# Both expert FFNs of a Macaron block on Trainium2: software pipeline two groups deep instead of three

## Chip, cores and metric

The kernel runs on one core of one Trainium2 chip. The metric is device microseconds (us) of one execution. Engines are named as in the profile: PE is TensorE's matmuls, PEld its weight loads, DVE VectorE, ACT ScalarE, POOL GpSimd, SP SyncE. A timeline row "start, us" gives the start in the span and the length.

## What is computed

Input x is 8 x 256 x 256 in float32, that is 2048 tokens of 256 channels. The block is FFN, attention, FFN, each with a layernorm ahead and a residual:

```
x = x + 0.5 * ffn(layernorm(x))
x = x + attention(layernorm(x))
x = x + 0.5 * ffn(layernorm(x))

ffn: shared = (silu(g_s) * y_s) @ w_shared_down,  y_s, g_s = split(x @ w_shared_up)
     scores = sigmoid(x @ w_gate); top 6 of 64 experts, weights normalised
     expert e takes its first 128 tokens (capacity 128); tokens past that are dropped
     up = x_disp @ w_up[e]  (256 -> 64);  h = silu(g) * v  (32 values)
     out = h @ w_down[e]    (32 -> 256);  routed = weighted sum of a token's 6 outputs
     return shared + routed
```

The attention has 16 heads of 16 channels, causal, mixed with a read from 4 memory matrices.

## The kernel before

One program holds the whole block: `moe(0)`, `attention_()`, `moe(1)` on each of five engines, written out by hand, each engine in its own order, tied by counting semaphores. Nothing is scheduled by a planner; an instruction that waits holds back all that is written behind it on its engine.

**The 64 experts are taken four at a time, as 16 groups.** Group g = 2i + u uses the buffers numbered u (g even or odd): `xg[u]` (rows of the group's tokens, 128 slots x 4 experts), `xdT[u]` (those rows transposed), bank 2+u (first product), `eg[u]`, `wg[u]`, `hbig[u]` and `hT[u]` (the hidden values and their transpose), `ysb[u]` (outputs). I write the work on a group by letters:

- T(g), `turn_rows`, line 1461: 8 PE transposes of `xg` into banks 0 and 1. It waits for the group's rows and for the copies out of banks 0 and 1 of the group before. It raises `t0_psum` and `t1_psum`.
- xd(g), `copy_xd`: ACT (line 693) copies bank 0, DVE (line 1023) bank 1 into `xdT[u]`. DVE first takes the reciprocals of the routing weights (line 1020, `meta_ready`), and in the second FFN works out where the outputs go (lines 1012 to 1016, `idx_ready`).
- U(g), `up`, line 1470: 16 PE matmuls, first product into bank 2+u.
- h(g): ACT's tanh (`tanh_up`, line 702), then five DVE instructions (`hidden`, lines 1031 and 1034). The four last write `hbig[u]`; their tile is shown as comb.
- TH(g), `turn_hidden`, line 1477: 4 PE transposes of `hbig[u]` into bank 4. It waits for h(g).
- hT(g), `copy_hT`, line 697: ACT copies bank 4.
- D(g), `down`, line 1487: 8 matmul instructions in the trace, second product into banks 5 and 6. It waits for hT(g) and for the output copies of g-1.
- y(g), `copy_y`: ACT (line 711) and DVE (line 1048) copy banks 5 and 6 into `ysb[u]`.

A step `estep(i, u)` of each engine for group g does, before the change, PE: T(g+3), TH(g), U(g+2), D(g). ACT: xd(g+3), hT(g), tanh(g+2), y(g). DVE: xd(g+3), h(g+2), y(g). Ahead of the first step stand T(0), T(1), U(0), T(2), U(1). The last three steps leave out what there is no group for.

**Rows come in and outputs go out differently in the two FFNs.** In the first, POOL gathers the rows (line 508): four indirect DMAs G(g) a group, one an expert, in order. G(g) for g from 2 waits until T(g-2) and the reciprocals of g-2 are done, since it writes the same `xg[u]`. SP stores the outputs of each group (line 352) after y(g). After the last gather POOL waits for all stores and starts the attention's first fetches of outputs (line 522). In the second FFN, SP loads the rows of a group (line 357), again behind T(g-2). POOL scatters the outputs, S(g), four indirect DMAs a group (line 549): the first waits for ACT's half of y(g), the third for DVE's. y(g) waits until S(g-2) has landed. When all is scattered, SP loads the table `ytab` back tile by tile (line 370) and DVE adds it to X (lines 1081 to 1084), then X is stored.

Ahead of each FFN's first group PE runs throwaway matmuls (`warm_up`, line 1325), 24 in the first and 10 in the second.

Of the kernel before, what the change touches and what calls it, by code (L numbers as in the profile page):

```python
# [39 lines left out]
NG = E // EG  # L40
# [60 lines left out]
def program(nc, x_in, w_tok, w_shared_down, w_up, w_down, w_q, w_k, w_v, w_o, memories, norms, gate, thirds, out, table, xtab, yslot, ytab):  # L101
    ctx = ExitStack()
    with ctx:
# [499 lines left out]
        def _(act):  # L603
# [5 lines left out]
            def moe(f):  # L609
# [79 lines left out]
                def copy_xd(i, u):  # L689
                    if not (isinstance(i, int) and 2 * i + u < 2 and not f):  # L690
                        act.wait_ge(up_psum, 2 * i + u + NG * f - 1)
                    act.wait_ge(t0_psum, 2 * i + u + NG * f + 1)
                    a.activation(xdT[u][:, 0, :], bank[0][:], ACT.Copy).then_inc(xd0_ready, 1)  # L693

                def copy_hT(i, u):
                    act.wait_ge(hT_psum, 2 * i + u + NG * f + 1)
                    a.activation(hT[u][:], bank[4][:], ACT.Copy, scale=0.25).then_inc(hT_ready, 1)

                def tanh_up(i, u):
                    act.wait_ge(up_psum, 2 * i + u + NG * f + 1)  # L700
                    v = bank[2 + u][:, 0:EG * 2 * H].rearrange("p (e h) -> p e h", e=EG)
                    a.activation(eg[u][:], v[:, :, 0:H], ACT.Tanh, scale=0.5).then_inc(eg_ready, 1)

                def copy_y(i, u):
                    act.wait_ge(y_psum, 2 * i + u + NG * f + 1)
                    if not (isinstance(i, int) and i == 0):
                        if f:
                            act.wait_ge(yA_out[u], i * 32)
                        else:
                            act.wait_ge(y_stored[u], i * 16)  # L710
                    a.activation(ysb[u][:, 0:2, :], bank[5][:].rearrange("p (e c) -> p e c", e=2), ACT.Copy)\  # L711
                     .then_inc(ya_ready, 1)

                def estep(i, u, rows_=True, ups=True):
                    if rows_:
                        copy_xd(i + 1 + u, 1 - u)
                    copy_hT(i, u)
                    if ups:
                        tanh_up(i + 1, u)
                    copy_y(i, u)  # L720

                copy_xd(0, 0)
                copy_xd(0, 1)
                tanh_up(0, 0)
                copy_xd(1, 0)
                tanh_up(0, 1)
                estep(0, 0)
                estep(0, 1)
                estep(1, 0)
                with act.Fori(1, NG // 2 - 2) as i:  # L730
                    estep(i, 1)
                    estep(i + 1, 0)
                estep(NG // 2 - 2, 1, rows_=False)
                estep(NG // 2 - 1, 0, rows_=False, ups=False)
                estep(NG // 2 - 1, 1, rows_=False, ups=False)
                if not f:
                    copy_shared()
# [125 lines left out]
        def _(dve):  # L863
            v = nc.vector
            own = Own(dve, dve_own)
# [49 lines left out]
            def moe(f):  # L915
# [90 lines left out]
                def copy_xd(i, u):  # L1006
                    gi = 2 * i + u
                    if not (isinstance(i, int) and gi < 2 and not f):
                        dve.wait_ge(h_ready, gi + NG * f - 1)
                    if f:  # L1010
                        dve.wait_ge(slots_loaded[u], i * 16 + 16)
                        own.link(v.tensor_tensor(higher[:], xg[u][:, :, C + E:C + E + TOPK],
                                                 own_key[:, bass.ds(EG * gi, EG), :].to_broadcast([P, EG, TOPK]), ALU.is_gt))
                        own.link(v.reduce_sum(rank[:], higher[:], AX.X))
                        own.link(v.tensor_tensor(rank[:], rank[:], xg[u][:, :, ROW - 1], ALU.add))
                        v.tensor_tensor(IDX[:, bass.ds(EG * gi, EG)], rank[:], own_slot[:, bass.ds(EG * gi, EG)], ALU.max)\  # L1016
                         .then_inc(idx_ready, 1)
                    else:
                        dve.wait_ge(rows_gathered[u], i * (16 * EG) + 16 * EG)
                    v.reciprocal(wg[u][:], xg[u][:].rearrange("p e c -> p (e c)")[:, bass.ds(EG * gi + C, EG, ROW + 1)])\  # L1020
                     .then_inc(meta_ready, 1)
                    dve.wait_ge(t1_psum, 2 * i + u + NG * f + 1)
                    v.tensor_copy(xdT[u][:, 1, :], bank[1][:]).then_inc(xd1_ready, 1)

                def hidden(i, u):
                    gi = 2 * i + u
                    dve.wait_ge(meta_ready, gi + NG * f + 1)
                    up = bank[2 + u][:, 0:EG * 2 * H].rearrange("p (e h) -> p e h", e=EG)
                    dve.wait_ge(eg_ready, gi + NG * f + 1)

                    own.link(v.scalar_tensor_tensor(eg[u][:], eg[u][:], 1.0, up[:, :, 0:H], ALU.add, ALU.mult))

                    for e in range(EG):
                        last = v.scalar_tensor_tensor(hbig[u][:, e * P + e * H:e * P + e * H + H], eg[u][:, e, :],
                                                      wg[u][:, e:e + 1], up[:, e, H:],
                                                      ALU.mult, ALU.mult)
                        if e < EG - 1:
                            own.mark(last)
                    last.then_inc(h_ready, 1)
# [9 lines left out]

                def estep(i, u, rows_=True, ups=True):  # L1050
                    if rows_:
                        copy_xd(i + 1 + u, 1 - u)
                    if ups:
                        hidden(i + 1, u)
                    copy_y(i, u)

                copy_xd(0, 0)
                copy_xd(0, 1)
                hidden(0, 0)
                copy_xd(1, 0)  # L1060
                hidden(0, 1)
                estep(0, 0)
                estep(0, 1)
                estep(1, 0)
                with own.loop(1, NG // 2 - 2, 14 if f else 8) as i:
                    estep(i, 1)
                    estep(i + 1, 0)
                estep(NG // 2 - 2, 1, rows_=False)
                estep(NG // 2 - 1, 0, rows_=False, ups=False)
                estep(NG // 2 - 1, 1, rows_=False, ups=False)  # L1070


# [243 lines left out]
        def _(pe):  # L1316
# [11 lines left out]
            def moe(f):  # L1328
# [121 lines left out]
                def turn_rows(i, u):  # L1450
                    gi = 2 * i + u
                    if f:
                        pe.wait_ge(slots_loaded[u], i * 16 + 16)
                    else:
                        pe.wait_ge(rows_gathered[u], i * (16 * EG) + 16 * EG)
                    if f or not isinstance(i, int) or i > 0 or u > 0:
                        pe.wait_ge(xd0_ready, gi + NG * f)
                        pe.wait_ge(xd1_ready, gi + NG * f)
                    for c, sem_ in enumerate((t0_psum, t1_psum)):
                        for e in range(EG):  # L1460
                            last = m.transpose(bank[c][:, P * e:P * e + P], xg[u][:, e, P * c:P * c + P], ident[:])  # L1461
                        last.then_inc(sem_, 1)

                def up(i, u):
                    gi = 2 * i + u
                    pe.wait_ge(xd0_ready, gi + NG * f + 1)
                    pe.wait_ge(xd1_ready, gi + NG * f + 1)
                    for e in range(EG):
                        for c in range(CC):
                            last = m.matmul(bank[2 + u][:, 2 * H * e:2 * H * e + 2 * H], xdT[u][:, c, P * e:P * e + P],  # L1470
                                            wup[:, c, EG * gi + e, :], start=(c == 0), stop=(c == CC - 1))
                    last.then_inc(up_psum, 1)
# [18 lines left out]
                def estep(i, u, rows_=True, ups=True):  # L1491

                    if rows_:
                        turn_rows(i + 1 + u, 1 - u)
                    turn_hidden(i, u)
                    if ups:
                        up(i + 1, u)
                    down(i, u)

                if f:  # L1500
# [3 lines left out]
                turn_rows(0, 0)  # L1504
                turn_rows(0, 1)
                up(0, 0)
                turn_rows(1, 0)
                up(0, 1)
                estep(0, 0)
                with pe.Fori(0, NG // 2 - 2) as i:  # L1510
                    estep(i, 1)
                    estep(i + 1, 0)
                estep(NG // 2 - 2, 1, rows_=False)
                estep(NG // 2 - 1, 0, rows_=False, ups=False)
                estep(NG // 2 - 1, 1, rows_=False, ups=False)
                if not f:
                    shared_all()
# [296 lines left out]
```

## Time and profile before

| what | us |
|---|---|
| three timed runs: lowest, median, highest | 742.98, 744.62, 747.91 |
| profiled execution, its own time | 740.88 |
| its span, first to last instruction | 738.7 |
| PE busy in the span | 540.1 (73%) |
| DVE busy | 440.2 (60%) |
| POOL busy | 340.3 (46%) |
| ACT busy | 292.3 (40%) |

The profile is of one execution, and its times are positions in the 738.7 us span. The experts of the first FFN run from 74 to 167 us, those of the second from 599 to 687 us. Busy time says little here: what counts in each stretch is which engine has no gaps, and what the others wait for. Where PE starts work without a wait, I take the start of its weight loads (PEld) as its place in time.

### The profile page before, as it was taken

The page shows a single profiled execution, that of the slowest core. Times are in us where ns is not written, and L with a number is a line of the kernel's source. Part 1 is how long each engine was busy: PE and PEld are TensorE (multiplying, and loading weights), DVE is VectorE, ACT ScalarE, POOL GpSimd, SP SyncE. Part 2 cuts the span into 40 slices and gives each one's busy share as a digit, 9 for nine tenths or more (in the row PEclk, how much of TensorE's full clock was granted, in tenths as well). Part 3 has the DMA queues.
Part 4 walks back from the last instruction along what each step waited for, and adds up shares of the span by engine and source line. Part 5 has one row for each costly group of instructions (what it writes and reads, how often), then busy time and mean ns, then how long its engine had stood idle before and what let it go on. Part 6 is the DMA issues. An engine that isn't in the chain of part 4 may idle for free.

```text
span 738.7 us, 11995 instructions
## 1 busy us (share of the span) xinstructions
PE 540.1 (73%) x3727; PEld 413.3 (56%) x3761; DVE 440.2 (60%) x1387; ACT 292.3 (40%) x681; POOL 340.3 (46%) x386
## 2 busy tenths in 40 slices
PE   4565799994336988989899898999876069998100
PEld 3463789883225564756557475666544049987000
DVE  5865244534356576777868677677564036664098
ACT  3553134431115464646546464655541013433000
POOL 5102777705544606046555661423347705777500
PEclk9977599997667999999999999999995579999655
DMA  9981477743297878376786848171113366783398
GB/s 353 376 278 55 131 214 228 236 149 102 73 257 194 236 240 196 118 149 228 174 233 165 237 150 172 55 173 56 65 58 117 131 185 199 247 240 110 128 421 332
DMA packets 81210, 137.76 MB, mean 187 GB/s; under 512 B 9296, under 2 KB 64912, under 8 KB 80784
## 3 DMA queue, kind: packets, MB, share of 16 engines
q1 hardware_dynamic: 65808, 89.61, 41.0%
q0 software_dynamic: 15360, 47.65, 20.2%
q8 instruction: 20, 0.33, 0.2%
q14 instruction: 22, 0.18, 0.1%
HBM read 69.77 MB, written 67.45 MB: 186 GB/s over the span
## 4 chain that ended last, share of the span: by engine, by line
PE 47%; DVE 21%; POOL 13%; issue 7%; DMA 6%; ACT 5%; POOLq 0%; ACTq 0%; SPq 0%; DVEq 0%
PE bank L1682 8%; PE bank L1487 7%; PE bank L1470 7%; POOL table L486 5%; POOL comb L522 4%; PE bank L1551 4%; PE bank L1461 4%; PE bank L1538 4%; PE bank L1348 3%; PE bank L1528 2%; DVE negmax L1106 2%; POOL ytab L549 2%; PE bank L1635 2%; DMA comb<-yslot,slot 2%; DVE comb L1091 2%
## 5 line engine op out<-in xcount | busy, mean ns | idle before, releaser
L746 ACT ACTIVATE Pr<-bank,negmax 128x128 f32<-128x128 f32 (+1 forms) x256 | 90.6, 422 | 152.0 <-DVE negmax L1106 151.9
L522 POOL DMA_INDIRECT comb<-yslot,slot x96 | 93.0, 969 | 51.3 <-issue 28.2
L486 POOL DMA_INDIRECT table<-xg,slot x84 | 84.8, 1010 | 48.1 <-issue 28.5
L508 POOL DMA_INDIRECT xg<-xtab,IDX x64 | 61.3, 958 | 64.6 <-DVE IDX L1003 45.4
L549 POOL DMA_INDIRECT ytab<-ysb,IDX x64 | 62.2, 972 | 41.7 <-DVE IDX L1016 22.8
L1106 DVE TENSOR_REDUCE negmax<-bank 128x2 f32<-128x512 f32 (+1 forms) x96 | 65.8, 686 | 21.6 <-PE bank L1531 15.3
L1538 PE MATMUL bank<-ident,Pr 128*128 128x128 f32 x384 | 60.4, 281 | 22.9 <-ACT Pr L746 21.4
L1487 PE MATMUL bank<-wdn,comb 128*128 (+1 forms) x256 | 62.4, 387 | 6.4 <-DVE ysb L1048 5.0
L1682 PE MATMUL bank<-mems,rest_sigma 128*128 128x512 f32 x128 | 63.5, 620 | 2.5 <-ACT V L773 2.4
L1470 PE MATMUL bank<-wup,xdT 128*128 (+1 forms) x512 | 63.9, 281 | 0.0
L1470 PEld LDWEIGHTS bank<-wup,xdT 128*128 128x128 f32 x512 | 63.1, 201 | 0.0
L1538 PEld LDWEIGHTS bank<-ident,Pr 128*128 128x128 f32 x384 | 46.4, 147 | 28.4 <-ACT Pr L746 26.3
L795 ACT ACTIVATE PT<-bank 128x512 f32<-128x512 f32 x96 | 58.3, 607 | 0.3 <-PE bank L1538 0.3
L1551 PE MATMUL bank<-PT,V 128*32 128x128 f32 x768 | 54.5, 283 | 0.0
L1487 PEld LDWEIGHTS bank<-wdn,comb 128*128 128x128 f32 x256 | 46.2, 190 | 12.4 <-issue 4.2
L1551 PEld LDWEIGHTS bank<-PT,V 128*32 128x32 f32 x768 | 28.6, 109 | 40.5 <-issue 30.2
L528 POOL TENSOR_TENSOR rstd<-ve,minus_half 128x2 f32<-128x2 f32 x8 | 5.7, 718 | 90.6 <-DVE ve L881 90.6
L1461 PE MATMUL bank<-ident,xg 128*128 128x128 f32 x256 | 37.6, 295 | 8.9 <-DMA xg<-xtab,IDX 6.3
L711 ACT ACTIVATE ysb<-bank 128x512 f32<-128x512 f32 x32 | 19.1, 598 | 55.7 <-PE bank L1487 55.7
L1461 PEld LDWEIGHTS bank<-ident,xg 128*128 128x128 f32 x256 | 31.9, 153 | 15.6 <-issue 8.3
L1048 DVE COPY ysb<-bank 128x512 f32<-128x512 f32 x32 | 22.1, 692 | 29.7 <-PE bank L1487 14.9
L693 ACT ACTIVATE xdT<-bank 128x512 f32<-128x512 f32 x32 | 19.0, 595 | 50.1 <-PE bank L1461 50.0
(280 smaller groups left out, 1057.7 us busy)
## 6 DMA issues: line engine op xcount, KB each, us to landing
ytab<-zrow SPq DMA_DIRECT2D x16, 768.0 KB
table<-zrow SPq DMA_DIRECT2D x8, 1316.0 KB
xg<-table SPq DMA_DIRECT2D x16, 658.0 KB
yslot<-ysb SPq DMA_DIRECT2D x16, 512.0 KB, 3.6
thirds<-part SPq DMA_DIRECT2D x48, 128.0 KB, 2.2
rows<-thirds SPq DMA_DIRECT2D x48, 128.0 KB, 4.5
rows<-ytab SPq DMA_DIRECT2D x8, 768.0 KB, 9.1
wup<-w_up SPq DMA_DIRECT2D x1, 4096.0 KB, 18.5
```

Source lines behind the costliest of these rows:

```text
L486: g.indirect_dma_start(out=table[:, :], out_offset=bass.IndirectOffsetOnAxis(slot[:, t, k:k + 1], 0), in_=rows_, in_offset=None).then_inc( ...
L508: g.indirect_dma_start(out=xg[gi % 2][:, e, 0:C + E], out_offset=None, in_=xtab[:, :], in_offset=bass.IndirectOffsetOnAxis(IDX[:, n:n + 1] ...
L522: g.indirect_dma_start(out=comb[:, t, k, :], out_offset=None, in_=yslot[:, :], in_offset=bass.IndirectOffsetOnAxis(slot[:, 2 * b + t, k:k ...
L549: g.indirect_dma_start(out=ytab[:, :], out_offset=bass.IndirectOffsetOnAxis(IDX[:, n:n + 1], 0), in_=ysb[gi % 2][:, e, :], in_offset=None)\
L746: last = a.activation(Pr[n % 2][:, w * i:w * i + w], bank[n % 2][:, w * i:w * i + w], ACT.Exp, bias=negmax[n % 2][:, i:i + 1])
L1106: v.tensor_reduce(negmax[n % 2][:, 0:k], bank[n % 2][:].rearrange("p (h t) -> p h t", h=k), AX.X, ALU.max, negate=True).then_inc(max_ready, 1)
L1461: last = m.transpose(bank[c][:, P * e:P * e + P], xg[u][:, e, P * c:P * c + P], ident[:])
L1470: last = m.matmul(bank[2 + u][:, 2 * H * e:2 * H * e + 2 * H], xdT[u][:, c, P * e:P * e + P], wup[:, c, EG * gi + e, :], start=(c == 0), s ...
L1487: last = m.matmul(bank[5 + e // 2][:, C * (e % 2):C * (e % 2) + C], hT[u][:, P * e:P * e + P], wdn[:, gi, :], start=True, stop=True)
L1538: last = m.transpose(bank[2 + n % 2][:, P * i:P * i + P], Pr[n % 2][:, P * i:P * i + P], ident[:])
L1551: last = m.matmul(bank[4 + t][QUAD * (h % 4):QUAD * (h % 4) + QUAD, P * (h // 4):P * (h // 4) + P], V[u][:, kb, h, :], PT[n % 2][:, P * i: ...
L1682: last = m.matmul(bank[6][:], sigma[u][:, c, P * (j // 2):P * (j // 2) + P], mems[:, c, 512 * (j % 2):512 * (j % 2) + 512], start=(c == 0) ...
```

## The change

The pipeline over groups is made one group shorter on PE, ACT and DVE alike. A step for group g is now PE: T(g+2), TH(g), U(g+1), D(g). ACT: xd(g+2), hT(g), tanh(g+1), y(g). DVE: xd(g+2), h(g+1), y(g). Ahead of the first step stand T(0), T(1), U(0). Only the last two steps leave anything out. POOL and SP keep their programs, buffers and waits; no instruction is added or taken away.

ACT:

```diff
                 def estep(i, u, rows_=True, ups=True):
                     if rows_:
-                        copy_xd(i + 1 + u, 1 - u)
+                        copy_xd(i + 1, u)
                     copy_hT(i, u)
                     if ups:
-                        tanh_up(i + 1, u)
+                        tanh_up(i + u, 1 - u)
                     copy_y(i, u)
```

DVE:

```diff
                     if rows_:
-                        copy_xd(i + 1 + u, 1 - u)
+                        copy_xd(i + 1, u)
                     if ups:
-                        hidden(i + 1, u)
+                        hidden(i + u, 1 - u)
                     copy_y(i, u)
```

PE, with the order of the whole stage:

```diff
                     if rows_:
-                        turn_rows(i + 1 + u, 1 - u)
+                        turn_rows(i + 1, u)
                     turn_hidden(i, u)
                     if ups:
-                        up(i + 1, u)
+                        up(i + u, 1 - u)
                     down(i, u)
...
                 turn_rows(0, 0)
                 turn_rows(0, 1)
                 up(0, 0)
-                turn_rows(1, 0)
-                up(0, 1)
                 estep(0, 0)
-                with pe.Fori(0, NG // 2 - 2) as i:
+                estep(0, 1)
+                with pe.Fori(1, NG // 2 - 1) as i:
+                    estep(i, 0)
                     estep(i, 1)
-                    estep(i + 1, 0)
-                estep(NG // 2 - 2, 1, rows_=False)
-                estep(NG // 2 - 1, 0, rows_=False, ups=False)
+                estep(NG // 2 - 1, 0, rows_=False)
                 estep(NG // 2 - 1, 1, rows_=False, ups=False)
```

ACT and DVE have the same edit around their steps.

## Rows read from the trace of the kernel before

**Rows 1.** Page, the chain that ended last, share of the span by engine
```profile
PE 47%; DVE 21%; POOL 13%; issue 7%; DMA 6%; ACT 5%; POOLq 0%; ACTq 0%; SPq 0%; DVEq 0%
```

**Rows 2.** One source line's instructions: POOL's gathers and scatters; durations ns min/median/max, first and last start
```profile
L508 POOL DMA_INDIRECT xg<-xtab,IDX x64: 945/949/1577, 67.1 to 146.6; - x64
...
L549 POOL DMA_INDIRECT ytab<-ysb,IDX x64: 968/972/974, 615.4 to 695.8; - x64
```

**Rows 3.** Timeline, first FFN: start, us, engine, what xcount [idle before <-releaser]
```profile
106.03 1.06 PE L1461 MATMUL bank<-ident,xg 128*128 128x128 f32 x8 [0.17 <-DMA xg<-xtab,IDX]
...
107.78 0.95 POOL L508 DMA_INDIRECT xg<-xtab,IDX  x1 [0.30 <-issue]
...
146.64 0.94 POOL L508 DMA_INDIRECT xg<-xtab,IDX  x1 [0.30 <-issue]
...
150.79 0.86 PEld L1461 LDWEIGHTS bank<-ident,xg 128*128 128x128 f32 x8 [0.32 <-issue]
```

**Rows 4.** Timeline, first FFN, one step: U, the end of h, the next TH
```profile
147.09 1.86 PEld L1470 LDWEIGHTS bank<-wup,xdT 128*128 128x128 f32 x16
...
149.84 0.72 DVE L1034 SCALAR_TENSOR_TENSOR comb<-eg,wg,bank 128x32 f32<-128x32 f32 x4
...
151.62 0.47 PEld L1477 LDWEIGHTS bank<-ident,comb 128*128 128x128 f32 x4
```

**Rows 5.** Timeline, first FFN, its first groups
```profile
85.47 0.72 DVE L1034 SCALAR_TENSOR_TENSOR comb<-eg,wg,bank 128x32 f32<-128x32 f32 x4
...
86.02 3.54 PEld L1470 LDWEIGHTS bank<-wup,xdT 128*128 128x128 f32 x16
...
89.43 1.61 PEld L1461 LDWEIGHTS bank<-ident,xg 128*128 128x128 f32 x8
...
91.03 0.87 PEld L1477 LDWEIGHTS bank<-ident,comb 128*128 128x128 f32 x4
...
92.75 0.94 POOL L508 DMA_INDIRECT xg<-xtab,IDX  x1 [0.30 <-issue]
...
93.70 1.60 PEld L1487 LDWEIGHTS bank<-wdn,comb 128*128 128x128 f32 x8
...
95.32 1.01 PEld L1461 LDWEIGHTS bank<-ident,xg 128*128 128x128 f32 x8
...
95.54 1.04 PE L1461 MATMUL bank<-ident,xg 128*128 128x128 f32 x8
```

**Rows 6.** Busy time by stretch: PE, PEld, DVE, ACT, POOL, then PEclk (granted clock)
```profile
91.00:92.00 1.00, 1.00 (x7) 1.00 (x6) 0.91 (x4) 0.29 (x1) 0.69 (x2) 0.54 0.48 133
```

**Rows 7.** Timeline, first FFN, its last groups and POOL's next work
```profile
153.84 1.60 PEld L1487 LDWEIGHTS bank<-wdn,comb 128*128 128x128 f32 x8
...
157.79 1.60 PEld L1487 LDWEIGHTS bank<-wdn,comb 128*128 128x128 f32 x8
...
160.97 1.59 PEld L1487 LDWEIGHTS bank<-wdn,comb 128*128 128x128 f32 x8 [0.97 <-ACT comb L697]
...
164.14 1.59 PEld L1487 LDWEIGHTS bank<-wdn,comb 128*128 128x128 f32 x8 [0.97 <-ACT comb L697]
...
170.84 0.97 POOL L522 DMA_INDIRECT comb<-yslot,slot  x1 [23.08 <-DMA yslot<-ysb]
```

**Rows 8.** Timeline, second FFN: its first groups, and POOL's first and last scatter
```profile
605.57 0.86 PEld L1461 LDWEIGHTS bank<-ident,xg 128*128 128x128 f32 x8 [1.35 <-DMA xg<-table]
...
608.87 0.86 PEld L1461 LDWEIGHTS bank<-ident,xg 128*128 128x128 f32 x8 [0.61 <-DMA xg<-table]
...
611.92 1.60 PEld L1487 LDWEIGHTS bank<-wdn,comb 128*128 128x128 f32 x8
...
615.35 0.97 POOL L549 DMA_INDIRECT ytab<-ysb,IDX  x1 [22.51 <-DVE IDX L1016]
...
616.75 1.60 PEld L1487 LDWEIGHTS bank<-wdn,comb 128*128 128x128 f32 x8
...
695.79 0.97 POOL L549 DMA_INDIRECT ytab<-ysb,IDX  x1 [0.31 <-issue]
```

More of the change, by code:

```diff
@@ L724, in moe @@
                 tanh_up(0, 0)
-                copy_xd(1, 0)
-                tanh_up(0, 1)
                 estep(0, 0)
                 estep(0, 1)
-                estep(1, 0)
-                with act.Fori(1, NG // 2 - 2) as i:
+                with act.Fori(1, NG // 2 - 1) as i:
+                    estep(i, 0)
                     estep(i, 1)
-                    estep(i + 1, 0)
-                estep(NG // 2 - 2, 1, rows_=False)
-                estep(NG // 2 - 1, 0, rows_=False, ups=False)
+                estep(NG // 2 - 1, 0, rows_=False)
                 estep(NG // 2 - 1, 1, rows_=False, ups=False)
@@ L1059, in moe @@
                 hidden(0, 0)
-                copy_xd(1, 0)
-                hidden(0, 1)
                 estep(0, 0)
                 estep(0, 1)
-                estep(1, 0)
-                with own.loop(1, NG // 2 - 2, 14 if f else 8) as i:
+                with own.loop(1, NG // 2 - 1, 14 if f else 8) as i:
+                    estep(i, 0)
                     estep(i, 1)
-                    estep(i + 1, 0)
-                estep(NG // 2 - 2, 1, rows_=False)
-                estep(NG // 2 - 1, 0, rows_=False, ups=False)
+                estep(NG // 2 - 1, 0, rows_=False)
                 estep(NG // 2 - 1, 1, rows_=False, ups=False)
@@ L1506, in moe @@
                 up(0, 0)
-                turn_rows(1, 0)
-                up(0, 1)
                 estep(0, 0)
-                with pe.Fori(0, NG // 2 - 2) as i:
+                estep(0, 1)
+                with pe.Fori(1, NG // 2 - 1) as i:
+                    estep(i, 0)
                     estep(i, 1)
-                    estep(i + 1, 0)
-                estep(NG // 2 - 2, 1, rows_=False)
-                estep(NG // 2 - 1, 0, rows_=False, ups=False)
+                estep(NG // 2 - 1, 0, rows_=False)
                 estep(NG // 2 - 1, 1, rows_=False, ups=False)
```

## The prediction, made before the changed kernel was built or run

> **What bounds the kernel now.** I read the page first, and on it the chain that ended last: it is PE for 47% of the span and POOL for 13% [rows 1]. In both expert stages that chain runs through PE's steps, which suggests that PE's order is the bound. The rows of POOL's two lines say otherwise, and they are what to read second [rows 2]. In the first FFN 64 gathers start between 67.1 and 146.6 us: 1.26 us each, 0.949 of it busy and 0.30 of issue between two, with no other gap. In the second, 64 scatters start between 615.4 and 695.8: 1.277 us each, again without a gap. A group is four of them: 5.01 us of gathers, 5.11 us of scatters. PE needs 4.83 us for a step (D to D, 611.92 to 616.75) [rows 8]. So both stages run at POOL's pace and PE follows 0.2 to 0.3 us a step faster, until it waits for a landing.
>
> Third, the timeline at the ends of the two streams. A stage that is one gapless stream has three parts: when the stream starts, its length, and what follows its end. The first stage starts its stream by itself (the indices) and ends with the groups still in the pipeline after the last rows land: last gather 146.64, T(15) at 150.79 [rows 3], D(12) to D(15) at 153.84, 157.79, 160.97, 164.14 [rows 7]. The second stage starts its stream when the first D is done: D(0) at 611.92, S(0) at 615.35 [rows 8]. The depth of the pipeline enters in just these two places, and in whether PE keeps up.
>
> **The change in the steady step.** No instruction is added; a step keeps T, TH, U, D and their lengths. What gets shorter is the distance from U(g+1) to TH(g+1): a whole step less. h is done 149.84 + 0.72 - 147.09 = 3.47 us after its U starts, and the next step's TH starts 4.53 us after that U [rows 4]. So the new order has 1.06 us of cover a step. ACT and DVE write their copies in the same order around it as before, so nothing new stands ahead of tanh or h. U(g+1) needs xd(g+1), copied a step earlier, as before. Cost: 0, bounds 0 to the rival below.
>
> **First FFN, the end (gain).** After T(15) the kernel before runs D(12), D(13), D(14), D(15). The new order has T(15) in the step of group 13, so three D follow. D(13) comes 3.05 us after T(15) starts, as D(12) did (150.79 to 153.84) [rows 3, 7]. D(14) has an U but no T ahead, as D(13) had: 3.95. TH(14) now comes just as h(14) is ready, which I price at 0.1. D(15) follows as D(15) did, behind ACT's two copies: 3.17. Together 10.27 against 164.14 - 150.79 = 13.35 [rows 3, 7]. Gain 3.1 us if the last rows land when they did.
>
> **First FFN, the start (loss).** They will not. G(5) waits for T(3), and T(3) moves back. PE's clock is at its lower level (1.2 GHz) here and rises at the end of 91 to 92 us, where the mean is 0.54 [rows 6]. The old order fits T(2), U(1), T(3) in before TH(0). The new one has TH(0) where U(1) stood, at 86.02, held until h(0) is done at 85.47 + 0.72 = 86.19; TH takes 0.87; U(1) takes 3.41 (86.02 to 89.43); D(0) starts at 90.5 [all rows 5]. At the full clock D takes 1.62 (93.70 to 95.32), at half 3.24; 1.4 us of it are past when the clock rises, 43%, and the rest takes 0.92. T(3) starts at 92.8 instead of 89.43, and is done 1.26 later (95.32 to 95.54 + 1.04), at 94.1 [rows 5]. G(5) started at 92.75 [rows 5]. POOL's lag behind a release is between 0.3, the gap between any two, and 0.7: G(8) started at 107.78 though T(6) was done only at 106.03 + 1.06 = 107.09, and there was no extra gap [rows 3, 5]. I take 0.6: G(5) at 94.7, 1.95 late. A gapless stream can't make that up, so the last rows land 1.95 late. Bounds of this debt: 0, if T(3) turned out early enough, to 2.95, if D(0) runs wholly at the lower clock. Later groups add nothing: T(4) done near 98.95 against G(6) due at 99.7; from then on T starts at the landing, as before. That loop is tight (last gather to T(15) is 4.15 us, so 3.76 + 4.15 + 1.1 + 0.7 = 9.7 of the 10.03 us that two groups take), but it is tight today as well [rows 2, 3].
>
> Net of the first FFN: 3.1 - 1.95 = 1.1 us (0.1 to 3.1). Behind it POOL's fetches start once the last store has landed, at 170.84 after 23 us of idleness [rows 7], and the attention's start hangs on those, so the 1.1 us is passed on.
>
> **Second FFN, the start (gain).** PE waits for loads: T(2) starts at 605.57 when its rows land. The old order then runs U(1), waits again, T(3) at 608.87, TH(0), U(2), D(0) at 611.92. The new one goes from T(2) straight to TH(0), U(1), D(0). From T to D with TH and U between is 3.05 (608.87 to 611.92), so D(0) starts at 608.62: 3.30 earlier [rows 8]. The clock is up by then. S(0) followed D(0) by 3.43 us and starts at 612.05. D(1) comes 4.83 later at 613.45, its copy 3.4 us after that at the latest, 616.9; S(1) is due at 612.05 + 5.11 = 617.16. The stream stays gapless, and the last scatter moves from 695.79 to 692.5 [rows 8]. The end of the stage does not matter, as D(15) is over long before its scatters. Nothing behind the last scatter changes. Gain 3.3 us (bounds 2.5, if PE's lead of 0.3 us is spent on one late load or landing, to 3.5).
>
> **Sum.** 1.1 + 3.3 = 4.4 us. Profiled execution: 740.88 - 4.4 = 736.5 us. The median of the runs shown is 3.74 above that execution, and I carry the difference over: 744.62 - 4.4 = 740.2 us.
>
> **Rivals.**
> *No debt at the start (738.2 us, 14%).* The first FFN gives its whole 3.1 us, 6.4 in all. For it: POOL's lag is inferred, and PE's clock may rise earlier under another mix. Against: PE's own work ahead of T(3) is a TH and a D longer, whatever the lag.
> *The first FFN gives nothing (741.3 us, 16%).* The debt is 3.1 or the tight loop adds to it. For it: the 0.3 us of slack a round.
> *The hidden product comes too late (747.4 us, 5%).* Place: TH(g+1) on PE, held by DVE's h(g+1). If DVE's two copies (0.69 us each) came ahead of h, it would be done at 3.47 + 1.38 = 4.85 after its U. PE, unheld, is at TH 4.34 after U, so a step is 4.83 + 0.51 = 5.34. That is 0.33 over the gathers for some 12 steps and 0.23 over the scatters for 15: 4.0 + 3.4 = 7.4 us against a gain of 4.4, so about 3 slower. It decides once h is over 1.06 us later than in rows 4. Against it: DVE's order has h ahead of y, and xd(g+2) is over by the time tanh is.
> *A gather is shut out by DVE (about 750 us, 2%).* The first of the gathers took 1577 ns against a median of 949, and no other group shows it [rows 2]. If the moved h instructions did that to one gather of each of 16 groups, the first stream would grow by 16 x 0.63 = 10 us, against 4.4 gained. Against: the median is taken beside the same h and copies. The Trainium skill (SBUF — State Buffer, section "SBUF: two separate sides") says that VectorE and GpSimd share a port pair as an exclusive lock, so that descriptors wait for some VectorE instructions; by that rule the order of DVE against POOL would matter here, and the trace so far shows it for at most one gather of 64.
> *The shorter pipeline does not reach the end (744.6 us, 8%).* The start of the scatters and of the fetches is set by something that I don't see, such as stores or clears of tables under way.
>
> **How the numbers follow.** The forecast has 55%, the rivals 14, 16, 5, 2 and 8. A measurement of this kernel can tell about 1% from no change, 7.4 us; the three runs shown spread by 4.9. The time has its own range of 738.5 to 742; with the rivals on both sides and the spread of a median it is 735.5 to 745.0, which leaves out the late hidden product, the shut-out gathers and a bit below. Faster by over 1% needs under 737.2: part of the first rival and of the spread, 10%. Slower by over 1% needs over 752: 4%. Within 1%: 86%.
>
> **What would show it.** In the changed profile: G(5) starts near 94.7 instead of 92.75, and all later gathers of 1.25 us without a gap; T(15) near 152.7; D(15) near 163.0; POOL's first fetch near 169.7. In the second FFN, T(2) to D(0) 3.05 us with no T(3) between, the first scatter 3.3 us nearer to T(2) than before, and 63 gaps of 0.30. TH should name no wait for DVE's hidden product. A gap in either stream after its first groups, or PE waiting for that product, would prove the steady step wrong; a G(5) on time would prove the debt wrong.

## The result, and the profile after

| | before | changed |
|---|---|---|
| median of 20 timed runs, us | 743.1 | 737.94 |
| lowest to highest | 736.85 to 747.91 | 732.71 to 742.87 |
| profiled execution, us | 740.88 | 736.97 |
| its span | 738.7 | 734.5 |

The ratio is 0.9933 with a 95% interval of 0.991 to 0.9956: 5.0 us less, 3.3 to 6.7. The forecast was 4.4 less. As a time it was 740.2, and 737.94 was measured: inside the range of 735.5 to 745.0, below the narrower 738.5 to 742. 1.5 us of that distance come from the starting point, as the 20 runs of the kernel before have their median at 743.1 and the three shown had 744.62. Runs of one kernel differ by 10 us, more than the change is worth, so the parts below are read from traces.

The page's chain that ended last is still led by PE, as in [rows 1], now with less of it:

```profile
PE 42%; DVE 22%; POOL 13%; issue 9%; DMA 7%; ACT 6%; SPq 0%; another core or an unknown queue 0%; POOLq 0%; ACTq 0%; DVEq 0%
```

POOL's two streams, by source line (durations min/median/max in ns, first and last start). They answer to [rows 2]:

```profile
L508 POOL DMA_INDIRECT xg<-xtab,IDX x64: 942/946/1577, 67.0 to 146.5; - x64
...
L549 POOL DMA_INDIRECT ytab<-ysb,IDX x64: 965/969/972, 611.3 to 691.5; - x64
```

The gathers fill the same place in the span. The scatters have the same length and stand 4 us earlier.

**One step**, the timeline rows that answer to [rows 4]:

```profile
146.96 1.86 PEld L1462 LDWEIGHTS bank<-wup,xdT 128*128 128x128 f32 x16
...
149.71 0.72 DVE L1030 SCALAR_TENSOR_TENSOR comb<-eg,wg,bank 128x32 f32<-128x32 f32 x4
...
151.55 0.47 PEld L1469 LDWEIGHTS bank<-ident,comb 128*128 128x128 f32 x4
```

This TH (151.55) now uses the very h that ended at 149.71 + 0.72 = 150.43, and it still does not wait: 1.12 us of cover.

**The start of the first FFN**, timeline; it answers to [rows 5]:

```profile
86.07 0.71 PEld L1469 LDWEIGHTS bank<-ident,comb 128*128 128x128 f32 x4 [0.19 <-DVE comb L1030]
86.76 2.46 PEld L1462 LDWEIGHTS bank<-wup,xdT 128*128 128x128 f32 x16
89.15 1.60 PEld L1479 LDWEIGHTS bank<-wdn,comb 128*128 128x128 f32 x8
90.77 1.01 PEld L1453 LDWEIGHTS bank<-ident,xg 128*128 128x128 f32 x8
...
92.72 0.94 POOL L508 DMA_INDIRECT xg<-xtab,IDX  x1 [0.41 <-issue]
```

TH(0) is held for h(0) as forecast. But U(1) takes 2.4 us and not 3.4, and D(0) runs wholly at the full clock. T(3) starts at 90.77, not at 92.8, and the gap ahead of G(5) is 0.41 against the usual 0.30. The windows of 1 us say why (PE, PEld, DVE, ACT, POOL, granted clock):

```profile
87.00:88.00 1.00, 1.00 (x7) 1.00 (x6) 0.01 (x1) 0.60 (x1) 0.69 (x2) 0.50 0.29 118
88.00:89.00 1.00, 1.00 (x11) 1.00 (x10) 0.00 (x0) 0.00 (x0) 0.69 (x2) 1.00 0.59 164
```

The clock is at its full level from 88 us on. In the profile that I predicted from it rose at the end of 91 to 92 [rows 6].

What held G(5) here is read on DVE (the same timeline):

```profile
91.19 0.69 DVE L1044 COPY ysb<-bank 128x512 f32<-128x512 f32 x1 [0.35 <-PE bank L1479]
...
91.80 0.17 DVE L1016 RECIPROCAL wg<-xg 128x4 f32<-128x4 f32 x1
```

G(5) waits for T(3) and for the reciprocals of group 3. In the new order these stand behind y(0), which waits for D(0); before the change they stood ahead of it. They end at 91.80 + 0.17 = 91.97, T(3) ends at 92.03, and G(5) starts at 92.72. In the profiles of this document 22 groups of gathers start late (idle time over 0.36 us where 0.30 is usual) with their start 0.75 to 0.76 us after the end of the reciprocals, while the distance from T ranges from 0.69 to 2.69. The one late group in which the reciprocals were over long before is G(5) in e3 below; it started 0.26 after T(3). So in the changed kernel the reciprocals hold G(5). They hang on D(0) as T(3) does, which is why the same figure comes out of either path.

**The end of the first FFN**, timeline; it answers to [rows 3, 7]:

```profile
146.48 0.95 POOL L508 DMA_INDIRECT xg<-xtab,IDX  x1 [0.30 <-issue]
...
150.72 0.85 PEld L1453 LDWEIGHTS bank<-ident,xg 128*128 128x128 f32 x8 [0.39 <-issue]
...
153.77 1.60 PEld L1479 LDWEIGHTS bank<-wdn,comb 128*128 128x128 f32 x8
...
157.72 1.60 PEld L1479 LDWEIGHTS bank<-wdn,comb 128*128 128x128 f32 x8
...
160.90 1.59 PEld L1479 LDWEIGHTS bank<-wdn,comb 128*128 128x128 f32 x8 [0.97 <-ACT comb L697]
...
167.60 0.96 POOL L522 DMA_INDIRECT comb<-yslot,slot  x1 [20.00 <-DMA yslot<-ysb]
```

After the last T come three D instead of four, 10.18 us from T(15) to D(15) against 13.35 before (I had 10.27).

**The second FFN**, timeline; it answers to [rows 8]:

```profile
598.29 1.59 PEld L1453 LDWEIGHTS bank<-ident,xg 128*128 128x128 f32 x8 [0.62 <-issue]
...
604.84 0.85 PEld L1453 LDWEIGHTS bank<-ident,xg 128*128 128x128 f32 x8 [1.10 <-DMA xg<-table]
...
607.89 1.60 PEld L1479 LDWEIGHTS bank<-wdn,comb 128*128 128x128 f32 x8
...
611.32 0.97 POOL L549 DMA_INDIRECT ytab<-ysb,IDX  x1 [19.23 <-DVE IDX L1012]
...
691.54 0.96 POOL L549 DMA_INDIRECT ytab<-ysb,IDX  x1 [0.30 <-issue]
```

From T(2) to D(0) it takes 3.05 us, to the first scatter 6.48; before, 9.78.

**Where the 4.2 us between the two spans are.** Cut at POOL's and PE's own starts: stream of gathers 0.1, last gather to first fetch 3.1 (24.20 to 21.12), first fetch to last scatter into the table -2.5 (421.0 to 423.5), from there to the first T -0.3, T(0) to first scatter 3.6 (16.63 to 13.03), stream of scatters 0.2. So in this pair the attention, which the change does not touch, took 2.5 us more. Most of it shows in the third of POOL's small instructions on the layernorm, after which all goes on alike:

```profile
240.90 0.71 POOL L528 TENSOR_TENSOR rstd<-ve,minus_half 128x2 f32<-128x2 f32 x1 [13.83 <-DVE ve L877]
```

and in the kernel before:

```profile
241.82 0.72 POOL L528 TENSOR_TENSOR rstd<-ve,minus_half 128x2 f32<-128x2 f32 x1 [9.27 <-DVE ve L881]
```

The lead of 3.2 us at the first fetch is 0.9 here. Whether that belongs to the change was the first thing to find out.

### The profile page after: what moved, and what is told of

It reads as the page before. It is cut to its first block, busy times and chain, and to the rows that moved or that the text cites. A ratio compares the mean times of both kernels' runs of the same rounds, so it can differ in the third digit from the quotient of the medians.

```text
span 734.5 us, 12001 instructions
## 1 busy us (share of the span) xinstructions
PE 541.1 (74%) x3727; PEld 412.1 (56%) x3761; DVE 439.9 (60%) x1387; ACT 292.3 (40%) x681; POOL 337.9 (46%) x386
## 4 chain that ended last, share of the span: by engine, by line
PE 42%; DVE 22%; POOL 13%; issue 9%; DMA 7%; ACT 6%; SPq 0%; another core or an unknown queue 0%; POOLq 0%; ACTq 0%; DVEq 0%
PE bank L1672 8%; POOL xg L508 5%; POOL table L486 5%; PE bank L1479 4%; PE bank L1462 4%; PE bank L1528 4%; PE bank L1541 4%; PE bank L1340 3%; PE bank L1625 3%; PE bank L1518 3%; DVE negmax L1098 2%; PE bank L1453 2%; DMA ytab<-ysb,IDX 2%; DVE comb L1083 2%; DVE st L865 1%
## 5 line engine op out<-in xcount | busy, mean ns | idle before, releaser
L1528 PEld LDWEIGHTS bank<-ident,Pr 128*128 128x128 f32 x384 | 46.5, 147 | 27.0 <-ACT Pr L742 24.9
L1453 PE MATMUL bank<-ident,xg 128*128 128x128 f32 x256 | 36.1, 288 | 6.9 <-DMA xg<-xtab,IDX 5.0
L1027 DVE SCALAR_TENSOR_TENSOR eg<-eg,bank 128x128 f32<-128x128 f32 x32 | 9.2, 288 | 48.3 <-ACT eg L702 48.3
```

What stands on the lines that cost most here:

```text
L1528: last = m.transpose(bank[2 + n % 2][:, P * i:P * i + P], Pr[n % 2][:, P * i:P * i + P], ident[:])
```

## The experiments

Two theories stood against each other. Mine: two gapless streams, a shorter end of the first and an earlier start of the second, everything else noise of the run. The rival: part of the gain is lost again in the attention, or the debt at the start is real. Stretches quoted below are differences of starts: "end" is last gather to first fetch, "start" is first T of the second FFN to first scatter, "attention" is first fetch to last scatter into the table. The kernels with an added line have their line numbers shifted by one or more.

### Half the change: first FFN only (e1), second FFN only (e2)

```diff
-                        copy_xd(i + 1, u)
+                        copy_xd(*((i + 1 + u, 1 - u) if f == OLD else (i + 1, u)))
```

and likewise for all steps and their loops. `f` is 0 in the first FFN and 1 in the second; `OLD`, the FFN that keeps the old order, is 1 in e1 and 0 in e2.

> The shorter pipeline in the first FFN alone. Theory A (the changed kernel's trace: T(3) was early enough, no debt): the first fetch of outputs by POOL comes 3.1 to 3.3 us earlier than in the kernel before, the scatters of the second FFN follow the start of that stage as before, and the time is 2.5 to 3.3 us shorter. Rival B (debt of the prediction): G(5) about 2 us late and the first fetch only 1.1 us earlier. Rival C (the first FFN's gain is swallowed in the attention, as the two traces show 3.2 us at the first fetch but 0.4 us at the last scatter into the table): the first fetch is 3 us earlier and the time is within 1 us of before.

> The shorter pipeline in the second FFN alone. Theory: from the first T to the first scatter it takes 12.9 to 13.3 us where the kernel before took 16.6, all 64 scatters are gapless, and the time is 3.3 to 3.8 us shorter. Rival: the scatters start early but get gaps, or the landings after them take longer, and the time is within 1 us of before. If the two halves add up, this and the other half come to the 5.0 us of the whole.

All ratios are to the kernel before, run beside the variant. e1 had 741.17 us, ratio 0.9997 (0.9968 to 1.0026); e2 had 742.05, ratio 0.9997 (0.9968 to 1.0027). In the traces each half does its part. In e1 the end is 21.07 us and the start 15.34; in e2 the end is 24.25 and the start 12.81. The profiled executions are 737.92 and 742.08 us, and the second of them has an attention of 427.2 us. So the places are confirmed, and the timed runs do not confirm the sizes: the intervals just leave out 3.1 us (0.42%) in e1 and 2.5 us (0.34%) in e2, while the whole change has 5.0. By time alone e1 is what rival C expected: the first fetch 3 us earlier and the time within 1 us of before. e2 is likewise within 1 us, as its rival said, though its scatters are gapless.

### The kernel before and the changed one once more (e5, e6)

> The kernel before, unchanged, a second profile. From POOL's first fetch of outputs to the last scatter into the table its first profile took 421 us, and five others (the changed kernel, both halves and two variants) 421.5 to 427 us. Theory (the attention's first batch varies from run to run with the moment at which PE's clock rises, whatever the expert stages do): this profile may lie anywhere in 420 to 427 us. Rival (the attention is slower because the code ahead of it changed): it lies at 421 us again, within 0.5.

> The changed kernel, unchanged, a second profile. Expected to repeat: 20.9 to 21.4 us from the start of the last gather to the first fetch (24.2 in the kernel before) and 12.9 to 13.3 us from the first T of the second FFN to the first scatter (16.6 before). Theory on the debt: the gap ahead of G(5) is 0.3 if the clock rises before 88 us and grows up to 2 us if it rises at 92 us. Rival: 0.41 again, whatever the clock does.

| profile | order, first / second FFN | gap ahead of G(5) | end | attention | start |
|---|---|---|---|---|---|
| before | old / old | 0.30 | 24.20 | 421.0 | 16.63 |
| e5 | old / old | 0.30 | 24.28 | 424.5 | 15.30 |
| e7 | old / old | 0.30 | 24.40 | 424.5 | 15.27 |
| e2 | old / new | 0.30 | 24.25 | 427.2 | 12.81 |
| e1 | new / old | 0.30 | 21.07 | 423.5 | 15.34 |
| changed | new / new | 0.41 | 21.12 | 423.5 | 13.03 |
| e6 | new / new | 0.30 | 21.16 | 424.0 | 12.74 |
| e8 | new / new | 0.60 | 21.16 | 424.4 | 12.64 |
| e4 | new / new | 0.30 | 21.15 | 426.6 | 13.16 |

The end is 24.2 to 24.4 with the old order and 21.1 to 21.2 with the new one: 3.1 us, without overlap. The attention lies between 421 and 427 us whichever order ran: the same kernel had 421.0 and 424.5, and e3 below, with the new order, had 421.5. Over all 14 profiles the mean is 424.4 with the old order in the first FFN (five, with e10) and 424.0 with the new one (nine). So the 421 of the first profile is no property of the old order, and a loss of 3 us in the attention is not there; one of 1 us could not be seen in this spread. The rival falls, and so does the first profile as a measure of the second FFN's start: 16.63 was a late one, and three others had 15.3. T(3) followed T(2) by 3.30 us there, 0.61 of it a wait for its rows [rows 8]; in e5 and e1 it followed by 2.76 and 2.56 without a wait. The usual gain at this place is 15.3 - 12.9 = 2.4 us.

The clock's rise, read in windows of half a us, came 20.4 to 21.4 us after the first gather in eight of these nine profiles (in the changed kernel at the end of 87.5 to 88, first gather at 66.96) and 24.9 after it in the one I predicted from. In the five profiles with the new order in the first FFN G(5) was late by 0 to 0.3 us, and the more the later the rise: by 0 where it came 20.4 to 20.8 us after the first gather, by 0.11 at 21.0 and by 0.30 at 21.4. None of the five had a rise at 24.9, so what the new order loses in such an execution is not measured.

### A late T(3) on purpose (e3)

```diff
                 estep(0, 0)
+                if not f:
+                    fill(10)
                 estep(0, 1)
```

`fill` runs throwaway matmuls of 512 columns into bank 7.

> The changed kernel with 10 throwaway matmuls (512 columns, 0.213 us each at the full clock) ahead of T(3) in the first FFN: T(3) 2.1 us later than without, 4.3 us where the clock is low. Theory (a gapless stream can't make up a late start): G(5) starts 0.6 us after the end of T(3), some 2.1 us later than 92.7, no later gather comes earlier by that, and the first fetch of outputs is 2.1 us later than in the changed kernel. Rival (PE's lead of 0.2 us a step and the slack between the landings absorb it): the last gather and the first fetch move by less than 1 us.

The timeline of POOL shows the gap ahead of G(5), put down to PE's transposes, and a small one ahead of G(6):

```profile
93.05 0.95 POOL L509 DMA_INDIRECT xg<-xtab,IDX  x1 [1.96 <-PE bank L1458]
...
98.30 0.94 POOL L509 DMA_INDIRECT xg<-xtab,IDX  x1 [0.55 <-issue]
```

The stream is 81.31 us long instead of 79.3 to 79.7: 1.9 us lost at the start are still lost 54 us later. That is the debt of the prediction, made to happen. The timed runs had 736.67 us (0.9942, 0.9909 to 0.9974), which does not show the 1.9 us beside the changed kernel's 737.94; this size is below what they resolve.

The same profile shows that the second stream is not gapless in every execution. Its scatters took 82.22 us, 2.0 more than elsewhere, and lost them in the middle:

```profile
661.42 0.97 POOL L550 DMA_INDIRECT ytab<-ysb,IDX  x1 [1.33 <-ACT ysb L712]
...
663.66 0.97 POOL L550 DMA_INDIRECT ytab<-ysb,IDX  x1 [1.27 <-issue]
```

Ahead of it an output copy waited 4.2 us for a scatter to land, D waited 1.8 us for that copy, the granted clock fell from 1.00 to 0.50 (656 to 660 us), and D took 3.68 us instead of 1.95. The throwaway matmuls are not in this FFN. It is one of the nine profiles with the new order here; in the five with the old order no D before the last group did this. Whether the shorter pipeline makes it more likely is not shown.

### The clock kept up (e4)

```diff
                 turn_rows(0, 0)
+                if not f:
+                    fill(14)
                 turn_rows(0, 1)
```

> The changed kernel with 14 throwaway matmuls between T(0) and T(1) of the first FFN, so that PE's granted clock is 1.0 from there on. Theory (the clock decides whether there is a debt): T(3) starts before 90 us in this and every run, G(5) has no gap ahead of it, and the first fetch comes as in the changed kernel's trace or 0.1 us earlier; time equal to the changed kernel's within its spread, or up to 1 us shorter if some of that kernel's runs had the clock rise late. Rival (the gap ahead of G(5) is not PE's): it stays at 0.41.

736.4 us, ratio 0.9938 (0.9909 to 0.9967). T(3) started at 89.20 and G(5) had no gap. The clock did not stay up, however: T(2) took 1.57 us, as at the lower level, after a wait for its rows. So e4 shows an early T(3), not a kept clock.

### The attention's first projections warmed up (e7, e8)

```diff
                 pe.wait_ge(aw_loaded, 112)
+                pe.wait_ge(combined, 1)
+                fill(14)
+                pe.wait_ge(combined, 2)
+                fill(8)
                 turn_x(0)
```

> The kernel before with 22 throwaway matmuls on PE between the experts and the attention's first transposes (14 once the first tile is summed, 8 once the second is), so that the first projections of the attention run at the full clock. Theory (the clock's moment is what moves the attention's first batch): each of the first two projections takes 1.8 to 2.0 us instead of up to 3.8, the span from the first fetch to the last scatter into the table is 419 to 422 us, and the time is 0 to 4 us shorter than the kernel before. Rival (the table clears and their traffic move it): the projections get shorter and that span still varies over 422.

> The changed kernel with the same 22 throwaway matmuls. Theory: against the kernel before with them, the expert stages give their whole 3.1 and 3.4 to 3.7 us, so the time is 6.5 us (4.5 to 8) below that of the kernel before with them. Rival (the first FFN's gain is lost in the attention by some fixed date, such as a clear of a table): the difference is 3.5 us or less.

This was a miss: 744.51 us (1.0044, 1.001 to 1.0078) for the old order, slower than without the fill, and 740.42 (0.9982, 0.9947 to 1.0018) for the new one, whose interval just overlaps that of the changed kernel. The fill did what it was for: in e7 the granted clock was 1.00 from 186 to 204 us, where the kernel before has 0.50 until 196. Yet the attention took 424.5 and 424.4. So a full clock in the first projections does not bring the attention to 421, and my theory falls. The pair is the change once more, 0.62% or 4.6 us apart. By the two intervals that is about 1 to 8 us, which holds the forecast band of 4.5 to 8 and the rival's 3.5 alike. In the traces the end is 3.2 us shorter and the start 2.6.

### h delayed (e9 with the new order, e10 with the old)

```diff
                     dve.wait_ge(eg_ready, gi + NG * f + 1)
+                    for _ in range(0 if f else 4):
+                        own.link(v.tensor_copy(scratch[:], bank[2 + u][:, 0:EG * 2 * H]))
```

> The changed kernel with four extra DVE copies of 256 columns (about 0.45 us each, 1.8 in all) ahead of each group's h in the first FFN. Theory (the new order has 1.06 us of cover, 0.87 when PE is not waiting for rows): h comes 5.3 us after its U starts, TH waits for it in every step, a step takes 5.8 us instead of 5.01, the gathers get a gap of 0.8 us a group (stream 80 to some 88 to 91 us) and the end after the last gather grows by some 3.6 us; time 10 to 14 us above the changed kernel. Rival (DVE's time is hidden in the new order as it was): stream 79.5 us, time within 2 us.

> The kernel before with the same four copies. Theory: h has a whole step of 5 us more, DVE's busy time a step goes from 2.6 to 4.4 us of 5.01, so the gathers stay gapless (79.4 to 79.6 us), the end after the last gather stays within 0.5 us of 24.2, and the time is within 2 us of before. Rival (DVE itself becomes the bound): gaps in the gathers here too, and then the run of the changed kernel with the copies shows nothing of the cover.

e9 had 753.59 us (1.0128, 1.0065 to 1.0191), e10 747.52 (1.0057, 1.0025 to 1.0089). The table of waits of PE in e9, 80 to 165 us (total, times, longest):

```profile
PE bank L1472 <- DVE comb L1033: 9.3, 12, 1.6
```

TH now waits for h in 12 steps, and each group's first gather is late, put down to DVE's reciprocals, which stand behind the copies and h:

```profile
121.85 0.94 POOL L509 DMA_INDIRECT xg<-xtab,IDX  x1 [1.04 <-DVE wg L1017]
```

1.04 - 0.30 = 0.74 us a group from 110 us on, that is steps of 5.74. The loop behind it can be read in the same place: U starts at 120.85, h ends 5.30 us later at 126.15, TH starts at 126.20 and the next U at 126.59, 5.74 after the one before. The stream grew from 79.5 to 91.7 us and the end from 21.1 to 25.9. This is the late hidden product, a rival of the prediction, made to happen, and its price per step was right (5.8 expected). The total was not: the ratio is 0.0195 above the changed kernel's, some 14.5 us against 10 to 14. For e10 I had expected no cost, and there is one: the stream is 82.8 us and the end 25.2. No TH waited; DVE's own queue did it, as the four copies put its reciprocals off (timeline of DVE, then of POOL):

```profile
119.38 1.80 DVE L1032 COPY scratch<-bank 128x256 f32<-128x256 f32 x4 [0.68 <-ACT eg L703]
...
122.17 0.68 DVE L1051 COPY ysb<-bank 128x512 f32<-128x512 f32 x1
122.77 0.17 DVE L1021 RECIPROCAL wg<-xg 128x4 f32 x1
```

```profile
134.88 0.94 POOL L509 DMA_INDIRECT xg<-xtab,IDX  x1 [1.18 <-DVE wg L1021]
```

Five groups of gathers started late by 0.1 to 1.1 us. Of the 12.2 us that the stream of e9 lost, 6.7 are the nine steps at 0.74, and those are the cover that the shorter pipeline gave up. The other 5.7 (the parts are rounded) were lost ahead of G(4), G(5) and G(6), while the granted clock was at 0.50 until past 96 us; there the late h, the slow clock and DVE's queue are not separated. In e10 the same place lost 0.5 and 0.9 us.

### DVE beside the gathers (e11)

The line added is that of e9 with two copies and `X[:, 0, :]` as source, so from SBUF to SBUF.

> The changed kernel with two extra DVE copies of 256 columns a group ahead of h in the first FFN, from SBUF to SBUF in float32. Rival of the prediction (such instructions shut POOL's descriptor writing out): the gathers that run beside them take over 1000 ns instead of 946, and the stream of 79.5 us grows by 0.2 us or more a group. Theory (it does not matter here): all gathers but the first stay at 942 to 955 ns and the stream at 79.4 to 79.6 us, as the two copies (0.6 us together) are inside the cover of 0.87.

```profile
L509 POOL DMA_INDIRECT xg<-xtab,IDX x64: 942/946/1572, 66.9 to 147.1; - x64
```

The least and the median of the gathers are those of the changed kernel, 942 and 946 ns, and the longest is the first, as in all runs. But two more are over 960 ns, which no other profile has: 0.98 us at 85.05 and

```profile
90.09 1.02 POOL L509 DMA_INDIRECT xg<-xtab,IDX  x1 [0.30 <-issue]
```

Both started beside a pair of copies (84.92 to 85.54, 90.00 to 90.62). And of the 16 pairs of copies four took 0.81 to 0.86 us instead of 0.62. The Trainium skill (SBUF — State Buffer, section "SBUF: two separate sides") says that a float32 copy from SBUF to SBUF on VectorE takes the port that GpSimd needs to write descriptors. By that, gathers beside such copies would be longer, and this trace agrees in two of 63, by 0.03 and 0.07 us; that the port is the cause is not shown. The forecast of 942 to 955 ns for all was wrong, and so was the rival's 0.2 us a group. The stream was 80.18 us, 0.7 longer, and most of that is DVE's queue again: the reciprocals of group 3, behind h(1) and y(0), ended at 92.39, and G(5) started 0.75 later with a gap of 0.78. G(13) had one of 0.45.

### Another first step (e12)

```diff
                 up(0, 0)
-                estep(0, 0)
+                if f:
+                    up(0, 1)
+                    turn_hidden(0, 0)
+                    turn_rows(1, 0)
+                    down(0, 0)
+                else:
+                    estep(0, 0)
```

and the same order on ACT and DVE.

> The changed kernel with another first step in the second FFN: PE runs U(1) and TH(0) ahead of T(2), while it would wait for the rows of group 2; ACT and DVE in the same order. Theory: the first scatter comes 11.5 to 11.9 us after the first T instead of 12.6 to 13.2, the 64 scatters stay gapless at 80.2 us, and the time is 1 us below the changed kernel's, which the timed runs may not resolve. Rival (D(0) is held by something else, such as the copy of TH(0)): the first scatter stays at 12.6 or more.

735.4 us, ratio 0.9879 (0.9827 to 0.9931), the lowest of all kernels here; its interval overlaps the changed kernel's. The timeline:

```profile
600.59 0.86 PEld L1464 LDWEIGHTS bank<-ident,xg 128*128 128x128 f32 x8 [1.00 <-issue]
602.53 0.86 PEld L1464 LDWEIGHTS bank<-ident,xg 128*128 128x128 f32 x8 [1.08 <-DMA xg<-table]
603.35 3.65 PEld L1473 LDWEIGHTS bank<-wup,xdT 128*128 128x128 f32 x32
606.88 0.47 PEld L1480 LDWEIGHTS bank<-ident,comb 128*128 128x128 f32 x4
607.32 0.90 PEld L1464 LDWEIGHTS bank<-ident,xg 128*128 128x128 f32 x8
608.27 1.59 PEld L1490 LDWEIGHTS bank<-wdn,comb 128*128 128x128 f32 x8
...
611.70 0.96 POOL L549 DMA_INDIRECT ytab<-ysb,IDX  x1 [16.96 <-DVE IDX L1018]
```

U(0) and U(1) run together while the rows of group 2 are on their way, and PE no longer waits for them. First T to first scatter is 11.11 us against 12.6 to 13.2, less than the 11.5 to 11.9 that I had expected, and the stream stays gapless at 80.27.

## Why the prediction was right, and where it was not

- **POOL's streams are the bound**: right. Both kept their length (79.5 and 80.2 us), and only their ends count. The one exception is the stream of scatters in e3, 82.2 us.
- **The steady step costs nothing**: right, with the cover as read. PE waited for h once, for 0.2 us, at TH(0). e9 shows what it costs once the cover is used up.
- **The first FFN's end, 3.1 us**: right, in every profile.
- **The first FFN's start, the debt of 1.95 us**: this term was mis-sized. It measured 0 to 0.3. That a late G(5) is never made up is what e3 shows; the number came from the moment at which the clock rose in one profile, 3.5 to 4.5 us later than in the others. The path was not quite right either: I had G(5) 0.6 us after the end of T(3), and the traces have it 0.75 after the reciprocals, which the new order puts behind y(0), and only 0.26 after T(3) where T(3) comes last. That both paths give the same figure here is luck. The gain of the first FFN is so 2.8 to 3.1 and not 1.1 us, which was my first rival, at 14%.
- **The second FFN's start, 3.3 us**: the mechanism is right and the pair of profiles gives 3.6, but the usual gain is 2.4. In the profile I read T(3) had waited for its rows; in e5 and e1 it had not, and the step that the new order leaves out was worth 2.6 to 2.8 us instead of 3.3.
- **The sum**: 4.4 us forecast, 3.1 + 2.4 = 5.5 by parts, 5.0 (3.3 to 6.7) measured. The two errors had opposite signs; that the sum came so near is luck.
- **Behind the first FFN all is passed on**: not to be seen in a single pair, where the attention's 421 to 427 us cover it. The 5.0 us of the whole speak for it, e1's ratio of 0.9997 against it; it is argued and not shown.

Open: why the two halves, timed alone, show less than their traces (together 0.06% or 0.4 us by the ratios, where the whole has 0.67%), and what moves the attention by up to 6 us. The fill ahead of it did not steady it.

## What to carry to other kernels

When one engine issues a gapless stream (here 64 indirect DMAs at 1.25 us), leave the averages and the chain's leader aside: a change of pipeline depth is worth what it does before the stream's first and after its last item. A shorter pipeline is free as long as the latency it exposes fits in the step, so read that cover in numbers before giving it up, and look at every queue that the slower producer shares: in e10 it was the reciprocals behind the copies that held the stream, and at the start of the changed kernel's the reciprocals behind y(0). And before a term is taken from the moment of a clock's rise or of one load, see it in a second profile of the same kernel.

## What the runs showed of the hardware

- PE's clock rose 20.4 to 21.4 us after the first gather in eight of the nine profiles of the table and 24.9 in one. Two profiles of one kernel had 24.9 and 21.0: it is not a constant of a kernel. In the first of them PE was busy without a gap from 80 us to the rise at 91.9, in the second from 78 to 86.7, both at a granted clock of 0.50.
- POOL's first gather took 1572 to 1577 ns in the profiles whose times are shown, all later ones 942 to 960, but for the two beside DVE's copies from SBUF to SBUF in e11.
- From the end of DVE's reciprocals to the gather that waited for them took 0.75 to 0.76 us in 22 cases. From PE's last transpose to the gather that waited for it took 0.26 in the one case there is, in e3 (T(3) over at 92.79).
- Twenty-two throwaway matmuls in an idle stretch of PE made the old order 0.44% slower (0.1 to 0.78), with no cause found.
